# A fourth tile size in a mixture-of-experts stage on one Trainium2 core

**Trace summary.** One profiled execution on the slowest core, in us unless ns is written; L12 is line 12 of the kernel. 1 busy time (PEld: TensorE's weight loads), 2 busy tenths in 40 slices (PEclk: granted clock), 3 DMA queues, 4 the chain that ended last, 5 costly groups with the idle time before them and its releaser, 6 DMA issues.

```text
span 941.1 us, 20456 instructions
## 1 busy us (share of the span) xinstructions
PE 872.7 (93%) x5882; PEld 732.2 (78%) x5882; DVE 531.3 (56%) x1367; ACT 537.6 (57%) x1063; POOL 398.6 (42%) x710
## 2 busy tenths in 40 slices
PE   6799999999973589999999999999999999999995
PEld 4577778777842378888888888888888888899995
DVE  2466666666649734536354545444466655677755
ACT  4365656666624646465656556464666666677750
POOL 3122222222217345454543535252555554578840
PEclk9999999999985779999999999999999999999999
DMA  8844454444203196252534243432223333355595
GB/s 286 266 153 151 151 152 153 149 158 162 83 1 134 57 394 221 91 179 91 171 99 146 102 135 112 136 107 74 89 90 107 100 109 102 124 179 162 160 296 192
DMA packets 97977, 137.01 MB, mean 146 GB/s; under 512 B 4066, under 2 KB 62562, under 8 KB 97634
## 3 DMA queue, kind: packets, MB, share of 16 engines
q1 hardware_dynamic: 97890, 136.00, 44.5%
HBM read 123.41 MB, written 8.39 MB: 140 GB/s over the span
## 4 chain that ended last, share of the span: by engine, by line
PE 63%; DVE 4%; issue 2%; ACT 0%; DVEq 0%; ACTq 0%
PE pair L1283 28%; PE pair L1256 27%; PE pair L1290 3%; PE pair L1265 3%; DVE x_rows L1346 1%; DVE bn L861 1%; DVE ret_q L852 1%; PE pair L83 1%; PE pair L749 0%; DVE pool_w L873 0%; DVEq L1056 0%; PE pair L741 0%; ACT ret_q L812 0%; DVE bn L865 0%; DVE x_all L856 0%
## 5 line engine op out<-in xcount | busy, mean ns | idle before, releaser
L1219 DVE TENSOR_TENSOR h_lo<-pair,h_hi 128x512 fp32r<-128x512 f32 (+1 forms) x224 | 132.2, 601 | 230.3 <-ACT pair L1155 226.4
L1045 POOL TENSOR_TENSOR wa_lo<-raw_a,wa_hi 128x1024 fp32r<-128x1024 f32 x54 | 136.9, 2535 | 211.1 <-ACT wa_hi L1127 211.1
L1154 ACT ACTIVATE h_hi<-pair 128x512 fp32r<-128x512 f32 (+1 forms) x224 | 118.6, 529 | 165.4 <-PE pair L1256 164.5
L1283 PE MATMUL pair<-h_hi,wb_hi 128*128 128x512 f32 (+1 forms) x448 | 160.4, 358 | 8.7 <-issue 8.7
L1256 PE MATMUL pair<-x_hi,wa_hi 128*128 128x512 f32 (+1 forms) x448 | 160.2, 357 | 0.0
L1256 PE MATMUL pair<-x_lo,wa_hi 128*128 128x512 f32 (+1 forms) x448 | 159.1, 355 | 0.0
L1283 PE MATMUL pair<-h_lo,wb_hi 128*128 128x512 f32 (+1 forms) x448 | 159.1, 355 | 0.0
L1256 PE MATMUL pair<-x_hi,wa_lo 128*128 128x512 f32 (+1 forms) x448 | 159.0, 355 | 0.0
L1283 PE MATMUL pair<-h_hi,wb_lo 128*128 128x512 f32 (+1 forms) x448 | 159.0, 355 | 0.0
L1155 ACT ACTIVATE pair<-pair 128x512 f32<-128x512 f32 (+1 forms) x224 | 118.0, 527 | 0.0
L1183 DVE SCALAR_TENSOR_TENSOR acc<-pair,slot_w,acc 128x64 f32 x408 | 90.6, 275 | 33.9 <-PE pair L1290 27.2
(11 more groups left out here) (203 smaller groups left out, 1388.6 us busy)
## 6 DMA issues: line engine op xcount, KB each, us to landing
acc<-in_ctx_dram SPq DMA_DIRECT2D x32, 1024.0 KB
raw_a<-in_L_ffn_Wa_dram SPq DMA_DIRECT2D x56, 512.0 KB, 3.6
raw_b<-in_L_ffn_Wb_dram SPq DMA_DIRECT2D x56, 512.0 KB, 3.9
own_a<-in_L_ffn_Wa_dram SPq DMA_DIRECT2D x16, 512.0 KB, 5.7
own_b<-in_L_ffn_Wb_dram SPq DMA_DIRECT2D x16, 512.0 KB, 6.6
x_all<-in_x_dram SPq DMA_DIRECT2D x8, 512.0 KB, 7.0
xnT<-in_ctx_dram SPq DMA_DIRECT2D x32, 128.0 KB
out_dram<-x_all SPq DMA_DIRECT2D x8, 512.0 KB, 3.0
```

The lines of the kernel that those rows point to most:

```text
L1045: eng.tensor_tensor(part_of(k, wa_s[q][1], wb_s[q][1]), part_of(k, raw_a, raw_b), part_of(k, wa_s[q][0], wb_s[q][0]).bitcast(F32), ALU.sub ...
L1154: act.activation(h_s[fc % 4][0][:, 0:n], hidden, ACT.Gelu_apprx_tanh).then_inc(gelu_done, 1)
L1219: dve.tensor_tensor(lo, psH[fc % 4][:, 0:size(t) * T], hi.bitcast(F32), ALU.subtract).then_inc(h_lo, 1)
L1283: last = pe.matmul(psZ[r][dc][:, 0:n], wb_s[q][a][:, fc, dc * P:(dc + 1) * P], h_s[fc % 4][b][:, 0:n], start=(fc == 0 and k == 0), stop=(f ...
```

**Timings so far.**

| what | before |
|---|---|
| median of 3 runs | 944.88 us (942.77 to 945.32) |
| profiled execution, its span | 943.0 us, 941.1 us |
| busy PE, DVE, ACT, POOL | 93%, 56%, 57%, 42% of the span |
| share of the chain that ended last: PE, issue, DVE | 63%, 2%, 4% |
| PE busy from 446.22 to 496.93 us (two tiles of 16 and one of 4) | 50.71 of 50.71 us |
| PE busy from 790 to 915 us (mostly tiles of 8) | 117.32 of 125.00 us |
| in it, PE idle at L1283, the down steps of wide tiles | 7.7 us, 9 times |
| load of one 512 KB part to landing, median: own_a, own_b; raw_a, raw_b | 5.7, 6.6; 3.6, 3.9 us |
| ACT high part of one weight part; both gelus of a step; DVE low part of the hidden values | 1.05; 1.1; 0.69 us |
| start of PE's down step for fc 2 in the tile that begins at 445.98 us | 456.50 us |
| DVE low part of 128x1024 weights: alone; beside POOL | 1.22; 3.34 us |

**Task.**

```python
B, T, D, E, TOP, FF = 128, 32, 256, 8, 3, 1024
x = x + xattn(layernorm(x), ctx)
x = x + retention(layernorm(x))
xn = layernorm(x)
probs = softmax(tanh(xn.mean(axis=1) @ W1 + b1) @ W2 + b2)      # one row per batch
w = the TOP largest of probs, divided by their sum, 0 elsewhere
for e in range(E):
    x = x + (gelu(xn @ Wa[e]) @ Wb[e]) * w[:, e]
```

**Patch.** The tile sequence becomes 17 tiles of 16, 9 of 8, 8 of 4 and 8 of 2 batches (kind D, plain fp32, in the buffers of the tiles of 4); the slots go from 408 to 392 and the tiles from 36 to 42. After nearly every tile of 16 there is now a narrow one (B, D, B, S), seven times. The low parts of the weights all move from POOL to DVE, at steps fc 2, 4, 6 and 7, and the high parts on ACT from fc 3 to 6 to fc 1, 3, 4 and 5. The first two tiles' loads are interleaved, the copy that seeds the accumulator is issued earlier, and the work on the slot weights is placed later on DVE and PE earlier. At the end a partition holds a whole batch, so the rows read back and the stores are in runs of 4 KB rather than 1 KB. The routing tables get a fourth kind.

```diff
-KINDS = "BMS"
-SIZE = dict(B=16, M=8, S=4)
-ORDER = "S" + "BBS" * 6 + "B" * 7 + "M" * 9 + "S"
+KINDS = "BMSD"
+SIZE = dict(B=16, M=8, S=4, D=2)
+ORDER = "S" + "BDBS" * 7 + "BBB" + "M" * 9 + "D"
+NK = len(KINDS)
 NUM = {k: ORDER.count(k) for k in KINDS}
-BASE = dict(B=0, M=NUM["B"] * SIZE["B"], S=NUM["B"] * SIZE["B"] + NUM["M"] * SIZE["M"])
+BASE = {k: sum(NUM[j] * SIZE[j] for j in KINDS[:i]) for i, k in enumerate(KINDS)}
 NSLOT = sum(NUM[k] * SIZE[k] for k in KINDS)
 TILES = len(ORDER)
-NSTEP = B // SIZE["S"]
-WIDE = [t for t in range(TILES) if ORDER[t] != "S"]
+LEAST = SIZE[KINDS[-1]]
+NSTEP = B // LEAST
+WIDE = [t for t in range(TILES) if ORDER[t] in "BM"]
...
+        sp.wait_ge(pads_made, 2)
+        for i0, i1 in ((0, NCH - 2), (NCH - 2, NCH)):
+            sp.wait_ge(xn_copied, 2 * i1)
+            for dc in range(DC):
+                sp.dma_start(acc_c[:, dc, :, i0:i1, :], xnT_c[:, dc, :, i0:i1, :]).then_inc(m.acc_seeded, 16)
         sp.wait_ge(m.x3_stored, 16 * NCH)
-        sp.wait_ge(xn_copied, 2 * NCH)
-
-    def seed(sp):
-
-        sp.wait_ge(pads_made, 2)
-        for dc in range(DC):
-            sp.dma_start(m.acc[:, dc, PAD:], xnT[:, dc, PAD:]).then_inc(m.acc_seeded, 16)
...
+    def slot_values(dve):
+
+        n = [0]
+
+        def done(ins):
+
+            n[0] += 1
+            ins.then_inc(v_late, 1)
+            dve.wait_ge(v_late, n[0])
+
+        by_rank = lambda t: t.unsqueeze(1).to_broadcast([P, TOP, E])
         dve.wait_ge(ex_ready, 1)
...
+    HIGH_AT, LOW_AT, LOW_X_AT = (1, 3, 4, 5), (2, 4, 6, 7), 3
...
-        def load(t):
+        def expert_of(t):
             plan, at = plan_of(sp, t)
-            e = sp.value_load(plan[1:2, ds(at, 1)], min_val=0, max_val=E - 1)
+            return sp.value_load(plan[1:2, ds(at, 1)], min_val=0, max_val=E - 1)
+
+        def load(t, e, k):
             w, s = wide_of(t), own_of(t)
+            if is_wide(t):
+                wait_for(sp, w_lo[k], w)
+                dst, landed = part_of(k, raw_a, raw_b), w_in[k]
+            else:
+                if s > 0:
+                    before = [u for u in range(t) if not is_wide(u)][-1]
+                    sp.wait_ge(down_done, downs(before))
+                dst, landed = part_of(k, own_a, own_b), own_in[k]
+            rows = wa[ds(e, 1), :, k * FF // 2:(k + 1) * FF // 2] if k < 2 else \
+                wb[ds(e, 1), (k - 2) * FF // 2:(k - 1) * FF // 2, :]
+            sp.dma_start(dst, rows.rearrange("e (c p) f -> p (e c) f", p=P)).then_inc(landed, 16)
+
+        own, first = expert_of(0), expert_of(1)
+        for t, e, k in ((0, own, 0), (0, own, 1), (0, own, 2), (1, first, 0), (0, own, 3), (1, first, 2), (1, first, 1),
+                        (1, first, 3)):
+            load(t, e, k)
+        for t in range(2, TILES):
+            e = expert_of(t)
             for k in PARTS:
-                if is_wide(t):
-                    wait_for(sp, w_lo[k], w)
-                    dst, landed = part_of(k, raw_a, raw_b), w_in[k]
-                else:
-                    if s > 0:
-                        before = [u for u in range(t) if not is_wide(u)][-1]
-                        sp.wait_ge(down_done, downs(before))
-                    dst, landed = part_of(k, own_a, own_b), own_in[k]
-                src = wa[ds(e, 1), :, k * FF // 2:(k + 1) * FF // 2] if k < 2 else \
-                    wb[ds(e, 1), (k - 2) * FF // 2:(k - 1) * FF // 2, :]
-                sp.dma_start(dst, src.rearrange("e (c p) f -> p (e c) f", p=P)).then_inc(landed, 16)
-
-        for t in range(TILES):
-            load(t)
-            if t == 1:
-                route.parts["seed"](sp)
+                load(t, e, k)
...
-            sp.dma_start(m.x3_back_rows[:, i * NG // 4 * D:(i + 1) * NG // 4 * D].rearrange("p (g d) -> p g d", d=D),
-                         x3_out[:, i * NG // 4:(i + 1) * NG // 4, :]).then_inc(m.x3_back[i], 16)
+            sp.dma_start(m.x3_back_rows[:, i * T // 4 * D:(i + 1) * T // 4 * D].rearrange("p (t d) -> p t d", d=D),
+                         x3_out[:, i * T // 4:(i + 1) * T // 4, :]).then_inc(m.x3_back[i], 16)
...
-            gather(pool, POOL, t, cols_s, 0, SIZE["S"]).then_inc(own_ready, 1)
+            gather(pool, POOL, t, cols_s, 0, size(t)).then_inc(own_ready, 1)
...
-        for k in (2, 3):
-            lo_part(pool, 0, k)
         gather_wide(1, SIZE["B"])
         for w, t in enumerate(WIDE):
-            if w + 1 < len(WIDE):
-                set_free(pool, w + 1)
-                for k in PARTS[0:3]:
-                    lo_part(pool, w + 1, k)
...
-            act.activation(own_h[fc % 4][:, :], psH[fc % 4][:, 0:NS], ACT.Gelu_apprx_tanh).then_inc(gelu_done, 1)
+            n = size(t) * T
+            act.activation(own_h[fc % 4][:, 0:n], psH[fc % 4][:, 0:n], ACT.Gelu_apprx_tanh).then_inc(gelu_done, 1)
...
-        high_x(0)
         for fc in range(FC):
             gelu_own(0, fc)
-            if fc >= 4:
-                high_w(0, PARTS[fc - 4])
+            if fc == 2:
+                high_x(0)
+            if fc in (5, 7):
+                high_w(0, PARTS[fc // 2 - 2])
         route.parts["copy_weights"](act)
+        for k in PARTS[2:]:
+            high_w(0, k)
...
-                if w < len(WIDE) and 3 <= fc < 7:
-                    high_w(w, PARTS[fc - 3])
+                if w < len(WIDE) and fc in HIGH_AT:
+                    high_w(w, PARTS[HIGH_AT.index(fc)])
...
+        route.parts["slot_values"](dve)
         low_x(0)
-        for k in (0, 1):
+        for k in PARTS:
             lo_part(dve, 0, k)
...
-                if fc == 4 and w < len(WIDE):
+                if fc == LOW_X_AT and w < len(WIDE):
                     low_x(w)
-                if fc == 7 and w < len(WIDE):
-                    lo_part(dve, w, PARTS[3])
+                if fc in LOW_AT and w < len(WIDE):
+                    lo_part(dve, w, PARTS[LOW_AT.index(fc)])
...
-                    last = pe.matmul(out, own_a[:, dc, fc * P:(fc + 1) * P], cols_s[:, dc, :], start=(dc == 0),
+                    last = pe.matmul(out, own_a[:, dc, fc * P:(fc + 1) * P], cols_s[:, dc, 0:n], start=(dc == 0),
...
-                    if t == 1:
-                        route.parts["slot_weights"](pe)
+                if t == 0 and fc == FC - 1:
+                    route.parts["slot_weights"](pe)
...
-                        o, c = g * D + dc * P, PAD + (i * G + 2 * h + g) * P
-                        last = turn(pe, psum[2 * (i % BUF) + h][:, o:o + P], m.acc[:, dc, c:c + P], m.ident[:, :])
+                        o, t = g * D + dc * P, i * G + 2 * h + g
+                        last = turn(pe, psum[2 * (i % BUF) + h][:, o:o + P], by_batch[:, dc, :, t], m.ident[:, :])
...
-            sp.dma_start(out_v[:, i * G:(i + 1) * G, :], x3_of(i).rearrange("p (g d) -> p g d", d=D)) \
+            sp.dma_start(out_v[:, i * G:(i + 1) * G, :], x3_of(i).rearrange("p (t d) -> p t d", d=D)) \
```

More of the change, by code:

```diff
@@ L1 @@
 from contextlib import ExitStack
+from itertools import product
 import concourse.bass as bass
@@ L25 @@
 FC = FF // P
-KINDS = "BMS"
-SIZE = dict(B=16, M=8, S=4)
-ORDER = "S" + "BBS" * 6 + "B" * 7 + "M" * 9 + "S"
+KINDS = "BMSD"
+SIZE = dict(B=16, M=8, S=4, D=2)
+ORDER = "S" + "BDBS" * 7 + "BBB" + "M" * 9 + "D"
+NK = len(KINDS)
 NUM = {k: ORDER.count(k) for k in KINDS}
-BASE = dict(B=0, M=NUM["B"] * SIZE["B"], S=NUM["B"] * SIZE["B"] + NUM["M"] * SIZE["M"])
+BASE = {k: sum(NUM[j] * SIZE[j] for j in KINDS[:i]) for i, k in enumerate(KINDS)}
 NSLOT = sum(NUM[k] * SIZE[k] for k in KINDS)
 TILES = len(ORDER)
-NSTEP = B // SIZE["S"]
-WIDE = [t for t in range(TILES) if ORDER[t] != "S"]
+LEAST = SIZE[KINDS[-1]]
+NSTEP = B // LEAST
+WIDE = [t for t in range(TILES) if ORDER[t] in "BM"]
 def fits():
[L44 to L50, removed]
+    for units in range(TOP * B // LEAST, (TOP * B + (LEAST - 1) * E) // LEAST + 1):
+        for bits in product(range(E + 1), repeat=NK - 1):
+            whole = units - sum(n * SIZE[k] // LEAST for n, k in zip(bits, KINDS[1:]))
+            if whole >= 0 and whole % (SIZE["B"] // LEAST) == 0:
+                need = whole // (SIZE["B"] // LEAST)
+                for k, n in zip(KINDS, bits + (0,)):
+                    over, left = max(0, need - NUM[k]), n
+                    need = left + 2 * over
+                if over:
+                    return False
     return True
@@ L575, in tables @@
     m.step_no = new.sb("step_no", [P, NSTEP])
-    m.width, m.region = new.sb("width", [P, 3, E]), new.sb("region", [P, 3, E])
-    m.lens = new.sb("lens", [P, 4, E])
-    m.in_part = new.sb("in_part", [P, 4, E])
+    m.width, m.region = new.sb("width", [P, NK, E]), new.sb("region", [P, NK, E])
+    m.lens = new.sb("lens", [P, NK + 1, E])
+    m.in_part = new.sb("in_part", [P, NK + 1, E])
     m.router_loaded = new.sem("router_loaded")
@@ L611, in build @@
         pool.iota(m.expert_no[:, :], pattern=[[1, E]], base=0, channel_multiplier=0, **whole)
```

(67 more changed lines are left out.)

**After the run.** The kernel now needs 13.2% more time.

The changed kernel takes 1068.74 us against 943.83 us before, both medians of 4 runs taken side by side: a ratio of 1.132 (95% interval 1.130 to 1.134), 125 us slower. The forecast was 1015 us, 985 to 1040.

A forecast was written before the change was run, and what follows sets the result against it. The prediction took TensorE to bound the expert tiles. To 944.9 us it added about 2 for tile sizes, low parts, start and end, and 70 for new waits, giving 1017 us; it predicted 1015 us, range 985 to 1040.

The forecast's parts named there:

- the price of the wait: At step 2's low part in 14 tiles of 16: TensorE needs it at 456.5, gets it about 461.5; 5 us each, 70 us.
- The tile of two: Expert tiles of 2: as many weight loads as a tile of 4, so 7.0 us each; eight add 56 us, net +13.
- The rival of column pace: Raw parts land in time, 64-column passes go at column pace, 3.6 us a tile: 920 us; chance of faster 0.12.
- The low parts on VectorE: Tiles of 8: low parts without POOL's contention remove most of the 7.7 us of idle time.
- Start and end: The kernel's start and end, as changed, together give back 3 to 4 us.

**Why the prediction was right in kind and too small.**

The main cause of the 125 us is a new wait in each of 14 tiles of 16: ScalarE's high part of the next wide tile's weights waits for a load (the raw part, 512 KB) that the sync engine issues behind the load of a narrow tile, and TensorE runs dry behind it. With only those two loads exchanged in the sync engine's order the kernel took 948.3 us instead of 1068.7.

- **The mechanism was right.** The prediction had the narrow tile's load wait for the previous narrow tile, the raw part queue behind it, ScalarE stand in order ahead of the gelu of step 2, and TensorE run out at the down step of step 2, in 14 tiles. The trace shows exactly 14 waits of ScalarE, 143.1 us, and 14 of TensorE, 90.2 us. Putting six tiles of 16 between narrow ones, with three tile sizes only, brought six such waits and 54.9 us.
- **The failed step is the price of the wait, 5 us a tile.** It was 8.6 us: a cycle of a wide and a narrow tile took 37.6 us with the wait ((839.63 - 350.54) / 13) and 29.0 without. Times 14 that is 121 us, not 70. Two terms make the difference. The first is the idle time of TensorE, 6.4 us on average. On the time scale of the profile before, the prediction had the raw part land at 459, 1 us after the last of the narrow tile's loads; in the changed kernel its issue came 2.8 us after the first of these loads and its use 7.7 us later, which is 460.5 on the same scale, and high part, gelus and low part took another 2.8 us. (The prediction's own terms add up to 461.9 where it wrote 461.5, so to 5.4 us and not 5.) The second is the clock, for which the sum had no term: after each of the 14 waits TensorE ran at 1.2 GHz for 3.1 to 6.1 us, 0.43 us a matmul instead of 0.23, which cost 2.0 us a tile, 28 us in all. The profile before shows such a stretch in its own first expert tile, behind 3.9 us of idle time: granted clock 0.71 from 330.5 to 345.5 us. The prediction did not use it.
- **The tile of two was sized right.** It was priced at 7.0 us by the pace of weight loads; it takes 7.2, since a pass of 64 columns starts 112 ns after the last, as one of 128 does. Eight of them against two tiles of 16 cost 14.0 us, 13.9 by the traces; the prediction had 13. The rival of column pace, 3.6 us a tile, is ruled out by the starts of the passes, and with the same mended order four sizes took 9.3 us more than three.
- **The low parts on VectorE: right.** The idle time of TensorE in the tiles of 8 fell from 7.7 to 1.7 us with three sizes, and the stretch from the seventh narrow tile's load to the end of the wide tiles by 7.2 us. With the high parts put back to steps 3 to 6 in the changed kernel it was 1.0 us, so the gain does not hang on their new steps. The changed kernel with the tile sequence of before took 939.0 us, 0.995 of before.
- **Start and end: half right.** Together they were to give 3 to 4 us. At the start time was lost: the first expert matmul came at 336.20 instead of 330.96, since the first load was issued at 330.36 and not at 326.94 and took 5.7 us to land. By the first down step of the first tile of 16 the changed kernel was 2.1 us behind (351.58 against 349.50). Which part of the changed start does this was not tried. At the end 3.4 us were won: from the last combine to the end it took 14.7 us instead of 18.1. With three sizes this was 17.6 us, so what the stores of 4 KB are worth stays open.

The sum as measured: 121 for the waits, 14 for the tiles and 2 for the start, less 7 for the low parts and 3.4 at the end, is about 127, against 126.2 us between the two profiled spans.

**What to carry to other kernels.**

When one queue issues all loads in the order of use, a load that waits for its buffer holds back every load behind it. Before a sequence of work is interleaved more finely, write down for each load what it waits for, what stands ahead of it, and when the engine in program order asks for it; here the loads of two tiles exchanged in the order were worth 120 us of 1069. Price an idle time of TensorE with the pace after it as well: 5.6 to 8.1 us of idle time cost 2.0 us more in slow matmuls, 1.9 to 2.4 us cost 1.7 us more, and none of ten waits of 0.18 to 1.55 us was followed by slow ones. And halving the moving columns of a plain fp32 matmul saved nothing here: a pass of 128 and one of 64 columns behind a weight load of 128 columns both took 0.11 us.

**What was not expected of the hardware.**

The clock had two outcomes, which went with the length of the wait, and the low one cost nearly as much after a wait of 2 us as after one of 6 or 8. After 5.55 to 8.08 us of idle time matmuls started every 0.43 us for 3.1 to 6.1 us (in the tile shown 4 us, at a granted 0.50). After 1.85, 2.25 and 2.41 us they did so too, for 3.75 us each time (0.54). After ten waits of 0.18 to 1.55 us, in the same kernel as these three, they went on at the full clock (1.00). And four 512 KB loads issued within 3 us behind four others took 7.0 and 7.9 us to land in the median (raw_a and raw_b, over all loads of wide tiles; 7.6 and 9.1 us for the two of raw_a in the tile shown); with the next wide tile's load first, spread out, they took 3.6 and 3.7 us, with the same bytes in both kernels.
